# Attention prologue: rope weights loaded and split earlier, statistics and masks moved, a narrower wait at the loop's entry

### What is the reference?

```
x: (32, 128, 512)   ctx: (32, 128, 512)   itok: (32, 128)
xn   = layernorm(x)
kv_c = ctx @ W_kvc                       # 128 wide
q_c  = xn @ W_dq                         # 192 wide
q_nope = q_c @ W_uq ; k_nope = kv_c @ W_uk ; v = kv_c @ W_uv   # 16 heads x 128
q_rope = rope(q_c @ W_qr) ; k_rope = rope(kv_c @ W_kr)         # 16 heads x 64, 64
scores = (q_nope . k_nope + q_rope . k_rope) / sqrt(192)
scores = where(k_id <= seg and k_id >= seg - 8, scores, -1e30)
x   = x + softmax(scores) @ v @ W_o
l   = layernorm(x) @ w_gate              # 8 experts, top 2, softmax of the two
x   = x + sum over the 2 experts of weight * (silu(h @ wi_0) * (h @ wi_1)) @ wo
```

### Which lines change?

The rope weights are loaded ahead of the first up weights. The scalar engine makes their high parts ahead of the queries' and keys' high parts, and the vector engine makes their low parts ahead of the queries' low part. The vector engine's constants and the first mask move to the same early place, and the first group's statistics move ahead of the up folds of heads 8 to 11; the second mask stays. The last units of the prologue come in another order: out fold 12, absorbed 6, absorbed 7, out folds 13, 14, 15. At the loop's entry the matrix engine waits for the eight absorbed queries and for the last units of banks 2, 3 and 4, and no longer for those of banks 5, 6 and 7.

```diff
 PRO_NAMES = ...
-    wa14 wa15 wb12 qa6 wb13 qa7 wb14 wb15""".split()
+    wa14 wa15 wb12 qa6 qa7 wb13 wb14 wb15""".split()
-PRO_SPLITS = """wkvc ctx x wdq kv qc kvc wqr0 wqr1 wa0 wa1 wa2 wa3 krt wb0 qt00 wb1 qt01 wb2 qt10 wb3 wa4
+PRO_SPLITS = """wkvc ctx x wdq kv wqr0 wqr1 qc kvc wa0 wa1 wa2 wa3 krt wb0 qt00 wb1 qt01 wb2 qt10 wb3 wa4
...
-    wa14 wa15 wb12 qa6 wb13 qa7 wb14 wb15""".split()
+    wa14 wa15 wb12 qa6 qa7 wb13 wb14 wb15""".split()
@@ sync
             load_small()
+            load_rope()
             load_up(0)
-            load_rope()
             load_out(0)
@@ tensor
             for h in (12, 13, 14, 15):
                 fold_up(h)
-            for i in (6, 7):
-                fold_out(i + 6)
-                absorbed_first(i)
-            fold_out(14)
-            fold_out(15)
+            fold_out(12)
+            absorbed_first(6)
+            absorbed_first(7)
+            for h in (13, 14, 15):
+                fold_out(h)
             pe.wait_ge(consts_ready, 3)
             pe.wait_ge(kz_ready, 2)
-            for k in U_PRO.end:
+
+            for i in range(8):
+                wait_drained(pe, U_PRO, f"qa{i}", 0)
+            for k in (2, 3, 4):
                 pe.wait_ge(drained[k], U_PRO.end[k])
@@ scalar
             latents(u, 0)
-            q_high(u, 0)
-            hi(u, "kvc", 0, flat(kv_hi[:, :, :]), 0, GT)
             act.wait_ge(w_qr, 32)
             act.activation(wqr0_hi[:, :], wqr0_r[:, :], ACT.Copy).then_inc(hi_done, 1)
             act.activation(wqr1_st[:, :], wqr1_r[:, :], ACT.Copy).then_inc(hi_done, 1)
+            q_high(u, 0)
+            hi(u, "kvc", 0, flat(kv_hi[:, :, :]), 0, GT)
... (the last units in the new order, as on tensor)
@@ vector
             latents_low(hs, u, 0)
+            constants()
+            weights_low("wqr0", wqr0_lo[:, :], wqr0_r[:, :], wqr0_hi[:, :]).then_inc(rope_split, 1)
+            weights_low("wqr1", wqr1_st[64:P, :], wqr1_r[64:P, :], wqr1_st[64:P, :]).then_inc(rope_split, 1)
+            mask(0, 0)
             q_low(hs, u, 0)
             keys_low(hs, u, 0, 0)
-            weights_low("wqr0", wqr0_lo[:, :], wqr0_r[:, :], wqr0_hi[:, :]).then_inc(rope_split, 1)
-            weights_low("wqr1", wqr1_st[64:P, :], wqr1_r[64:P, :], wqr1_st[64:P, :]).then_inc(rope_split, 1)
             folded_up(0)
...
             folded_out(6)
             folded_out(7)
+            stats_in(0)
             for h in (8, 9, 10, 11):
                 folded_up(h)
             for i in (2, 3, 4, 5):
                 folded_out(i + 6)
                 absorbed(hs, u, 0, i)
-            constants()
-            stats_in(0)
-            mask(0, 0)
             mask(0, 1)
             for h in (12, 13, 14, 15):
                 folded_up(h)
... (the last units in the new order, as on tensor)
```

More of the change, by code:

```diff
@@ L1197, in _ @@
                 folded_up(h)
[L1198 to L1202, removed]
+            folded_out(12)
+            absorbed(u, 0, 6)
+            absorbed(u, 0, 7)
+            for h in (13, 14, 15):
+                folded_out(h)
             with act.Fori(0, G - 1) as g:
@@ L1657, in _ @@
                 folded_up(h)
[L1658 to L1662, removed]
+            folded_out(12)
+            absorbed(hs, u, 0, 6)
+            absorbed(hs, u, 0, 7)
+            for h in (13, 14, 15):
+                folded_out(h)
             dve.wait_ge(spare_st, 16)
```

### What did one profiled run look like?

How to read it: one execution, slowest core, us unless ns; L and a number is a source line. 1 busy time by engine, 2 the same in 40 slices (tenths; PEclk the granted TensorE clock), 3 DMA queues, 4 the chain that set the end, 5 groups by cost and what they waited for, 6 DMA issues and landing times.

```text
span 1667.1 us, 32626 instructions
## 1 busy us (share of the span) xinstructions
PE 1559.7 (94%) x9600; PEld 1362.0 (82%) x9601; DVE 1166.1 (70%) x2417; ACT 754.5 (45%) x2001; POOL 507.9 (30%) x656
## 2 busy tenths in 40 slices
PE   6899999999999999999999999999984999999994
PEld 5789898988989898988989898888963878778883
DVE  5767677777768677777777677776765856656663
ACT  3555353535445353535445453535442544444442
POOL 2112121122212111221212111221204667766674
PEclk8999999999999999999999999999995999999997
DMA  8111111110111111010111011010305655556654
GB/s 318 33 39 39 44 57 38 38 50 32 44 44 41 41 50 50 25 50 31 44 44 57 31 44 50 32 44 28 99 26 193 168 101 101 102 102 110 113 101 76
DMA packets 71465, 113.76 MB, mean 68 GB/s; under 512 B 8336, under 2 KB 34192, under 8 KB 71440
## 3 DMA queue, kind: packets, MB, share of 16 engines
q1 hardware_dynamic: 52512, 73.79, 12.8%
q0 software_dynamic: 18928, 39.66, 12.8%
HBM read 76.92 MB, written 36.50 MB: 68 GB/s over the span
## 4 chain that ended last, share of the span: by engine, by line
PE 79%; issue 6%; DMA 4%; DVE 4%; ACT 2%; POOLq 2%; POOL 2%; DVEq 0%; SPq 0%; ACTq 0%
PE bank L629 22%; PE bank L630 21%; PE bank L631 21%; PE bank L763 3%; DMA rows_out<-ysb,ids 3%; PE bank L801 2%; PE bank L693 1%; PE bank L694 1%; PE bank L957 1%; PE bank L673 1%; DMA xg<-xn_rows,idg 1%; PE bank L672 1%; PE bank L792 1%; PE bank L682 1%; DVE tT_lo L1261 1%
## 5 line engine op out<-in xcount | busy, mean ns | idle before, releaser
L1019 ACT ACTIVATE tT_hi<-bank 128x512 fp32r<-128x512 f32 x256 | 151.0, 596 | 233.6 <-PE bank L763 161.0
L1035 ACT ACTIVATE probs<-probs,negmax 128x128 f32<-128x128 f32 x512 | 199.8, 392 | 98.2 <-DVE negmax L1301 96.7
L1838 POOL TENSOR_TENSOR rotc<-rotc,rots 128x256 f32<-128x256 f32 x64 | 47.2, 737 | 590.1 <-DVE rots L1346 590.1
L1261 DVE TENSOR_TENSOR tT_lo<-bank,tT_hi 128x512 fp32r<-128x512 f32 x256 | 174.0, 686 | 55.9 <-ACT tT_hi L1019 53.6
L629 PE MATMUL bank<-Bo_hi,tT_hi 128*128 128x512 f32 x512 | 205.0, 400 | 0.2 <-DVE tT_lo L1261 0.2
L630 PE MATMUL bank<-Bo_lo,tT_hi 128*128 128x512 f32 x512 | 202.3, 395 | 0.0
L631 PE MATMUL bank<-Bo_hi,tT_lo 128*128 128x512 f32 x512 | 202.1, 395 | 0.0
L1930 POOL DMA_INDIRECT rows_out<-ysb,ids x72 | 124.7, 1732 | 87.9 <-DVE ysb L1766 36.4
L630 PE MATMUL bank<-kvT_lo,q_abs 128*128 128x128 f32 x512 | 141.5, 276 | 0.0
L631 PE MATMUL bank<-kvT_hi,q_abs 128*128 128x128 f32 x512 | 140.7, 275 | 0.0
L1296 DVE SCALAR_TENSOR_TENSOR probs<-bank,rstd,outside 128x512 f32<-128x512 f32 x128 | 95.5, 746 | 60.1 <-PE bank L631 60.1
(11 more groups left out here) (246 smaller groups left out, 4482.5 us busy)
## 6 DMA issues: line engine op xcount, KB each, us to landing
xn<-x_t SPq DMA_DIRECT2D x16, 512.0 KB, 3.4
xin<-x SPq DMA_DIRECT2D x16, 512.0 KB, 4.2
x<-x SPq DMA_DIRECT2D x32, 256.0 KB, 2.6
rows_out<-x SPq DMA_DIRECT2D x32, 256.0 KB, 2.0
xn_rows<-xn SPq DMA_DIRECT2D x32, 256.0 KB, 2.0
wi<-L_ffn_wi SPq DMA_DIRECT2D x16, 512.0 KB, 4.5
xn<-ctx SPq DMA_DIRECT2D x15, 512.0 KB, 3.4
up_r<-W_up SPq DMA_DIRECT2D x4, 1024.0 KB, 13.5
```

The lines of the kernel that those rows point to most:

```text
L1019: act.activation(dst, o[:, n0:n1], ACT.Copy).then_inc(hi_done, 1)
L1035: ins = act.activation(probs[:, h, :], probs[:, h, :], ACT.Exp, bias=negmax[:, h:h + 1], accum_out=rowsum[:, h:h + 1])
L1261: ins = dve.tensor_tensor(dst, o[p0:p1, n0:n1], hi_part.bitcast(F32), ALU.subtract)
L1838: pool.tensor_tensor(c_[:, :, 0:h], c_[:, :, 0:h], s_[:, :, h:R], ALU.subtract).then_inc(rot_done, 1)
```

### How long did it take before?

| | us |
|---|---|
| median of 3 runs | 1663.15 |
| lowest, highest | 1662.5, 1669.02 |
| the profiled execution | 1669.09, span 1667.1 |
| PE busy in the span | 1559.7 (94%) |
| DVE busy | 1166.1 (70%) |
| ACT busy | 754.5 (45%) |

### What was predicted before the run?

The matrix engine was taken to bound the kernel. Gains of 2.7 + 2.5 + 1.5 + 1.9 = 8.6 us, up to 10, were taken as 9, giving 1654 us, with a range of 1650.5 to 1659.

### Faster or slower?

Change in run time: -0.83%.

The kernel after takes 1651.17 us (median of 4, 1650.72 to 1652.45) against 1664.74 us for the kernel before beside it (median of 4, 1662.5 to 1669.02): a ratio of 0.9917, with a 95% interval of 0.9893 to 0.9941. In a second comparison it took 1652.18 us against 1663.63 us, a ratio of 0.9927 (0.9897 to 0.9956). So by the medians it is 11 to 14 us faster.

The account below looks back on a forecast made before the run.

Parts of the forecast that it names:

- the rope weights: Prologue, first rope product: the matrix engine's 3.6 us wait for their low parts shrinks, 2.7 to 3.5 us gained.
- the wait behind the masks: Late prologue: the matrix engine's 3.5 us wait for the folded weights shrinks to about 1 us, 2.5 us gained.
- the clock behind it: Work after the folded-weights wait: products slowed to 0.41 us from 0.28 mostly recover, some 1.5 us back.
- the loop's entry: Start of the loop: the 1.9 us wait for the last low part of the folds goes, all 1.9 us gained.
- the larger rope term: Upper end of the gain at the first rope product, 3.5 us; said to bring the sum up to 10 us.
- the forecast's first sentence: Whole kernel: the matrix engine bounds it, and idling before the loop's entry moves the run's end by the same amount.
- The strongest way to the other side: Statistics at 50 us delay the banks, the clock drops elsewhere: only the entry's wait gained, 3 us lost, about 1664 us.

Follow-up runs that it names:

- the three parts: Kernel before with only rope weights, only constants, first mask and statistics, or only last units' order and entry wait changed: ratios 0.9966, 1.0006, 0.9955.

### Why was the prediction right, and in which term it was not?

The forecast was 1654 us (1650.5 to 1659) from 1663.15, with four terms: 2.7 us for the rope weights, 2.5 us for the wait behind the masks, 1.5 us for the clock behind it and 1.9 us for the loop's entry, a sum of 8.6 us taken as 9. (With the larger rope term, 3.5 us, the sum is 9.4 and not the 10 that it gave.) Measured were 1651.17 us and, timed again, 1652.18 us, 13.6 and 11.5 us below the kernel before beside them. The direction, the range and the place of the gain were right: in the two profiles the loop's first score moved from 73.32 to 63.88 us, 9.44 us, and what follows up to the last rank sum is as long in both (1177.7 us). That the profiles moved by so nearly the 9 us is in part chance: the profile of before that the forecast read was the earliest of four, and from their mean the move is 10.4 us.

The rope weights. Their split was a wait of 3.6 us ahead of the first rope product, and it was said that only 2.7 to 3.5 us of it would arrive, as the vector engine is dense behind it. That holds. The product starts 3.62 us earlier, the up fold of head 12 some 2.9 us earlier (58.37 to 55.42 us), and with only the rope weights moved the loop started 2.7 us ahead of the mean of four profiles of the kernel before. What the forecast did not name are two things that nearly cancel: the products behind this wait too had run at 1.2 GHz (0.66 granted from 27 to 32 us, which is 1.00 in the kernel after), and the matrix engine's wait for GpSimd's rotary sums grew from 0.7 us (0.7 to 1.5 in the four profiles of before) to 2.6 us.

Constants, statistics and masks. The matrix engine's wait behind them was to shrink from 3.5 to about 1 us, without a stall where the statistics were put. It shrank to 0.67 us, and the matrix engine has no wait between 47 and 57 us, where the statistics now stand.

The clock behind that wait. Some 1.5 us were to come back, since products there took 0.41 us that take 0.28 elsewhere. In the kernel after they take 0.28 us, and what is left of the 9.44 us after the other terms (2.9, 2.8 and 1.9) is about 1.8 us. With only the constants, the first mask and the statistics moved the slow products were gone too, and the stretch from the up fold of head 12 to the first score took 10.6 us instead of 14.6 to 15.0: 4.1 to 4.4 us, where the forecast has 2.5 + 1.5.

The loop's entry. This is the step that was mis-sized. The wait of 1.88 us for the last folds' low parts was priced at itself. In the kernel after it measured 11.4 us: with only this wait put back it took 1663.57 us against 1652.18 us beside it, and showed no gain over the kernel before at 1663.63 us. In the kernel before, taking the wait away and reordering the last units gave 6.4 us (3.0 to 12.2 by the interval). In the profile of the kernel after with the wait put back the wait is 1.93 us, and 2 us after it the granted clock falls to 0.50, which is 1.2 GHz, and stays there until 82 us. The first group's score products start 0.21 us apart instead of 0.12, and the group takes 78.8 us instead of 72.4. So 8.3 us of the 11.4 are seen, 1.9 for the wait and 6.4 behind it; the rest would be in the expert stage, which is 3.6 us longer in the one profile than in the other, and stays open. The kernel with only the statistics moved shows the same: its loop began at 70.7 us, ahead of every profile of before, yet its first group took 80.4 us and its median did not move (1666.63 against 1665.8 us). That is also where the forecast's first sentence failed, that whatever the matrix engine idles before the entry moves the end by the same amount: it does so only while the clock of the first group stays as it was.

Main cause. The kernel is faster by 11 to 14 us because the prologue reaches the loop about 10 us earlier (64.2 us in the mean of two profiles of after, 74.6 in the mean of four of before), and because it enters the loop without a wait, so that the first group did not run at 1.2 GHz: no profile without the wait had it (0 of 4), three of seven with it did. In the kernel before, it was one profile of four, with 154.9 us to the first rank sum instead of 145.8 to 147.8. By a rough estimate a quarter of those 8 us, 2 us, goes on top of the 10.4: 12.4 us, between the 11.5 and 13.6 us of the two comparisons. One profile in four is a thin base for the quarter. That the wait brings the slow stretch about is shown by the kernel with the wait put back, in its time and in the mean clock of its ten runs (0.972 to 0.976, where 21 runs with the narrow wait have 0.977 to 0.981).

The narrower wait is what lets the earlier statistics pay. With the wide wait the rope weights alone still brought 5.9 us in the median (1.8 to 9.3 by the interval), and the statistics alone nothing; the two together, in the kernel after with the wide wait, reached the loop 8.2 us ahead of before's mean (66.4 us), and of that the median kept 0.1 us and the ratio 3 us, not clear of noise.

The Trainium skill, in TensorE: Matmul & The Clock Gate, section "HAM oscillation — how this bites in real kernels", describes a kernel in which the matrix engine waits long enough between its stretches of work that its clock falls back to half, so that each stretch behind a wait starts slow. The traces agree: 0.66 granted behind the 3.6 us and the 3.5 us wait of before, 1.00 in the same places of the kernel after, where the first wait is gone and the second is 0.67 us. The same page, under "What's actually happening", has activity release the clock again. Here products stood back to back at 1.2 GHz for 13.5 us, from 68.6 to 82.1 us, before it came back; the measurement decides.

The strongest way to the other side had been that the clock drops at another place. The whole change escaped that, but two variants ran into it, the statistics moved alone and the whole change with the wide wait, and the forecast had it together with statistics that delay the banks. In fact no such delay came (no wait of the matrix engine between 47 and 57 us); where the clock dropped, the entry's wait stood, and the drop cost 6.4 to 8.0 us in the first group.

What stays open. Why the kernel with all of the change but the narrow wait seems to fall to the slow clock in nearly all executions (mean clock 0.9737, none of ten above 0.976), and the kernel before, which has the same wait, in one profile of four. The visible difference is that before has, in the 12 us ahead of its entry, the 3.5 us wait and slow products behind it. So has the kernel with only the rope weights moved, whose one profile escaped, and the one with only the statistics moved has neither and was caught. No run told what in them matters. Nor was it tried what makes the expert stage take 405 to 416 us from execution to execution.

### What carries over to other kernels?

A wait of the matrix engine can cost more than its length when slower-clocked work follows, here 11.4 us for 1.93: look at the granted clock in the 20 us behind it, not only at the idle time, and price it from a run with the wait put back. The entry of a loop is such a place: wait there only for what the first products read and for the banks they overwrite, and let the last drains run under them. And a change that shortens a prologue can be worth nothing by its median while the profile shows the loop's start gained, as with the statistics moved alone, if the clock then falls at the next wait. One profile of each kernel is not enough to read a few us from: of four profiles of the same kernel one had the slow first group and three had not.

### What did the runs show of the hardware that was not expected?

The slow stretch at the loop's start lasted 13.5 us (68.6 to 82.1 us) in one kernel and some 17 us in two other profiles, with PE shown as busy for 5.00 of 5.00 us; the slow stretches behind the waits earlier in the prologue of before took 3.4 us (0.66 granted in 5 us, in the first profile). The same score products run at the full clock when no wait stands at the entry (1.00 from 65 to 80 us in the kernel after), and in three of the four profiles of before also behind the wait of 1.88 us (1.00 from 75 to 80 us).

One kernel's runs spread by 19 us (31 executions of before beside the three parts: 1658.47 to 1677.22 us), and the time follows the mean granted clock: a correlation of -0.86, with 0.977 in the three shortest and 0.969 or 0.970 in the three longest. Single profiles of one kernel put the loop's entry anywhere from 73.3 to 75.4 us.
